# The update after the second layer of a graph network, in five chunks of 625 nodes on three engines

### Which function is being tuned?

```python
loop = jnp.arange(n)                      # the self loop: every node is its own neighbour
row, col = jnp.concatenate([row, loop]), jnp.concatenate([col, loop])
norm = dinv[row] * ew * dinv[col]
h = x @ W
out = segment_sum(h[row] * norm[:, None], col) + b
out = jax.nn.elu(out)
mu, var = out.mean(axis=0), out.var(axis=0)          # over the nodes
out = (out - mu) * rsqrt(var + EPS) * bn_gamma + bn_beta
m, v = out.mean(axis=-1), out.var(axis=-1)           # over the 128 columns
out = (out - m) * rsqrt(v + EPS) * ln_gamma + ln_beta
x = x + out
h = jnp.maximum(_layernorm(x, axis=-1), 0.0)         # the next layer's input
x = x + next_layer(h)
```

### What was edited?

The update stage works on five chunks of five windows (625 nodes). VectorE adds the two sums, ScalarE scales the rows, VectorE adds the bias and clips, ScalarE raises, VectorE joins the ELU, and TensorE adds up columns chunk by chunk. The ELU's -1 is folded into the column mean and the centring. The squares for the column variance are ScalarE's. In the normalising part, row sums come from accumulators of VectorE's operations (`accum_out`) and row variances from accumulators of ScalarE's squares, on one window of 128 columns at a time; the reciprocal deviations are applied as scalars of single rows. ScalarE writes the ReLU rows and the two roundings, and VectorE takes the rests, all in a software pipeline over the chunks. The layernorm's bias is added to X while TensorE sums squares. The self loop's rows are copied into the first sum at the start of the edge pass ahead, instead of a memset, and so need no addition. GpSimd's clearing of `acc` starts after the last chunk's join.

```diff
@@ -1194,11 +1194,15 @@
-            if kind != "attend":
+            if kind == "mlp":
                 v.memset(acc[:, :, :], 0.0).then_inc(cleared, 1)
+            if kind == "gcn":
+                v.tensor_copy(accw[0][:, :, 0:D], aux[:, :, :]).then_inc(cleared, 1)
+                v.memset(acc[:, 1, :], 0.0).then_inc(cleared, 1)
             dve.sem_inc(added, 4)
             if kind != "attend":
-                dve.wait_ge(cleared, 3 if kind == "mlp" else 2)
+                dve.wait_ge(cleared, 3)
...
+FIVE = 5
+fives = [slice(w, w + FIVE) for w in range(0, NW, FIVE)]
+row_sum, row_mean, row_var, row_std, row_rstd = (stat[:, i, :] for i in range(4, 9))
+out_sum, out_mean, out_var, out_std, out_rstd, out_shift = (stat[:, i, :] for i in range(9, 15))
+beside = lambda row: row.unsqueeze(1).broadcast_to([WN, FIVE, D])
...
-    link(v.tensor_tensor(h, accw[0][:, :, 0:D], accw[1][:, :, 0:D], ALU.add))
-    link(v.tensor_tensor(h, h, a, ALU.add))
-    link(v.tensor_tensor(h, h, over_windows(dinv), ALU.mult))
-    link(v.tensor_tensor(h, h, over_nodes(vecs[:, 0, :]), ALU.add))
-    v.tensor_scalar(a, h, 0.0, None, ALU.min).then_inc(elu_in, 1)
-    dve.wait_ge(elu_out, 1)
-    link(v.scalar_tensor_tensor(out=h, in0=h, scalar=0.0, in1=a, op0=ALU.max, op1=ALU.add))
-    v.tensor_scalar(h, h, -1.0, None, ALU.add).then_inc(col_in, 1)
+    def join(c):
+        v.tensor_tensor(H[:, fives[c], :], accw[0][:, fives[c], 0:D], accw[1][:, fives[c], 0:D], ALU.add).then_inc(joined, 1)
+    def clip(c):
+        a = aux[:, fives[c], :]
+        dve.wait_ge(scaled, c + 1)
+        link(v.tensor_tensor(a, a, beside(vecs[:, 0, :]), ALU.add))
+        v.tensor_scalar(H[:, fives[c], :], a, 0.0, None, ALU.min).then_inc(clipped, 1)
+    def make_elu(c):
+        h = H[:, fives[c], :]
+        dve.wait_ge(raised, c + 1)
+        v.scalar_tensor_tensor(out=h, in0=aux[:, fives[c], :], scalar=0.0, in1=h, op0=ALU.max, op1=ALU.add).then_inc(elu_made, 1)
+    for i in range(L + 2):
+        if i < L:
+            join(i)
+        if 1 <= i <= L:
+            clip(i - 1)
+        if i >= 2:
+            make_elu(i - 2)
     dve.wait_ge(summed, 1)
-    link(v.tensor_scalar(brow[:, 0, :], bank(0, WN, D), 1.0 / N, None, ALU.mult))
-    link(v.tensor_tensor(a, h, over_nodes(brow[:, 0, :]), ALU.subtract))
-    v.tensor_tensor(h, a, a, ALU.mult).then_inc(col_in, 1)
+    link(v.tensor_scalar(brow[:, 0, :], bank(0, WN, D), 1.0 / N, -1.0, ALU.mult, ALU.add))
+    for c in range(L):
+        v.scalar_tensor_tensor(out=aux[:, fives[c], :], in0=H[:, fives[c], :], scalar=-1.0, in1=beside(brow[:, 0, :]),
+                               op0=ALU.add, op1=ALU.subtract).then_inc(centred, 1)
+    link(v.tensor_tensor(X[:, :, :], X[:, :, :], over_nodes(vecs[:, 4, :]), ALU.add))
     dve.wait_ge(summed, 2)
...
-    link(v.tensor_tensor(a, a, over_nodes(brow[:, 3, :]), ALU.mult))
-    link(v.tensor_tensor(a, a, over_nodes(vecs[:, 2, :]), ALU.add))
-    normalise(dve, link, squared, rooted, 2, a)
-    link(v.tensor_tensor(a, a, over_windows(rstd), ALU.mult))
-    link(v.tensor_tensor(a, a, over_nodes(vecs[:, 3, :]), ALU.mult))
-    link(v.tensor_tensor(a, a, over_nodes(vecs[:, 4, :]), ALU.add))
-    link(v.tensor_tensor(X[:, :, :], X[:, :, :], a, ALU.add))
+    dve.wait_ge(centred, L)
+    def norm_columns(c):
+        a = aux[:, fives[c], :]
+        link(v.tensor_tensor(a, a, beside(brow[:, 3, :]), ALU.mult))
+        for w in range(fives[c].start, fives[c].stop):
+            last = v.scalar_tensor_tensor(out=aux[:, w, :], in0=aux[:, w, :], scalar=1.0, in1=vecs[:, 2, :], op0=ALU.mult,
+                                          op1=ALU.add, accum_out=row_sum[:, w:w + 1])
+        link(last)
+        v.tensor_scalar(row_mean[:, fives[c]], row_sum[:, fives[c]], -1.0 / D, None, ALU.mult).then_inc(rows_in, 1)
+    def norm_rows(c):
+        dve.wait_ge(rows_rooted, c + 1)
+        link(v.reciprocal(row_rstd[:, fives[c]], row_std[:, fives[c]]))
+        for w in range(fives[c].start, fives[c].stop):
+            last = v.scalar_tensor_tensor(out=aux[:, w, :], in0=aux[:, w, :], scalar=row_mean[:, w:w + 1], in1=vecs[:, 3, :],
+                                          op0=ALU.add, op1=ALU.mult)
+        link(last)
+        for w in range(fives[c].start, fives[c].stop):
+            last = v.scalar_tensor_tensor(out=X[:, w, :], in0=aux[:, w, :], scalar=row_rstd[:, w:w + 1], in1=X[:, w, :],
+                                          op0=ALU.mult, op1=ALU.add, accum_out=out_sum[:, w:w + 1])
+        link(last)
+        v.tensor_scalar(out_mean[:, fives[c]], out_sum[:, fives[c]], -1.0 / D, None, ALU.mult).then_inc(sums_in, 1)
+    def make_shift(c):
+        dve.wait_ge(sums_rooted, c + 1)
+        link(v.reciprocal(out_rstd[:, fives[c]], out_std[:, fives[c]]))
+        v.tensor_tensor(out_shift[:, fives[c]], out_mean[:, fives[c]], out_rstd[:, fives[c]], ALU.mult).then_inc(shifts_made, 1)
+    def take_high(c):
+        dve.wait_ge(high_out, c + 1)
+        v.tensor_tensor(aux[:, fives[c], :], H[:, fives[c], :], held3[:, fives[c], 0, :], ALU.subtract).then_inc(rest_made, 1)
+    def take_middle(c):
+        dve.wait_ge(middle_out, c + 1)
+        v.tensor_tensor(held3[:, fives[c], 2, :], aux[:, fives[c], :], held3[:, fives[c], 1, :], ALU.subtract)
+    for i in range(L + 4):
+        if i < L:
+            norm_columns(i)
+        if 0 <= i - 1 < L:
+            norm_rows(i - 1)
+        if 0 <= i - 2 < L:
+            make_shift(i - 2)
+        if 0 <= i - 3 < L:
+            take_high(i - 3)
+        if 0 <= i - 4 < L:
+            take_middle(i - 4)
     v.tensor_tensor(X[:, :, :], X[:, :, :], H[:, :, :], ALU.add)
...
-    pool.wait_ge(elu_in, 1)
+    pool.wait_ge(joined, L)
     pool.memset(acc[:, :, :], 0.0)
...
+    def scale_rows(c):
+        act.wait_ge(joined, c + 1)
+        for w in range(fives[c].start, fives[c].stop):
+            last = nc.scalar.activation(aux[:, w, :], H[:, w, :], ACT.Copy, scale=dinv[:, w:w + 1])
+        last.then_inc(scaled, 1)
+    def raise_rows(c):
+        act.wait_ge(clipped, c + 1)
+        nc.scalar.activation(H[:, fives[c], :], H[:, fives[c], :], ACT.Exp).then_inc(raised, 1)
+    for i in range(L + 1):
+        if i < L:
+            scale_rows(i)
+        if i >= 1:
+            raise_rows(i - 1)
+    for c in range(L):
+        act.wait_ge(centred, c + 1)
+        nc.scalar.activation(H[:, fives[c], :], aux[:, fives[c], :], ACT.Square).then_inc(squared, 1)
...
+    def spread_of(c, rows, mean_, var_, std_, made, rooted):
+        act.wait_ge(made, c + 1)
+        for w in range(fives[c].start, fives[c].stop):
+            last = nc.scalar.activation(H[:, w, :], rows[:, w, :], ACT.Square, bias=mean_[:, w:w + 1],
+                                        accum_out=var_[:, w:w + 1])
+        act_chain(last)
+        nc.scalar.activation(std_[:, fives[c]], var_[:, fives[c]], ACT.Sqrt, bias=eps[:, 0:1], scale=1.0 / D).then_inc(rooted, 1)
+    def make_rows(c):
+        act.wait_ge(shifts_made, c + 1)
+        for w in range(fives[c].start, fives[c].stop):
+            last = nc.scalar.activation(H[:, w, :], X[:, w, :], ACT.Relu, bias=out_shift[:, w:w + 1], scale=out_rstd[:, w:w + 1])
+        last.then_inc(rows_out, 1)
+        act.wait_ge(rows_out, c + 1)
+        act.copy(held3[:, fives[c], 0, :], H[:, fives[c], :]).then_inc(high_out, 1)
+    def make_middle(c):
+        act.wait_ge(rest_made, c + 1)
+        act.copy(held3[:, fives[c], 1, :], aux[:, fives[c], :]).then_inc(middle_out, 1)
+    for i in range(L + 3):
+        if i < L:
+            spread_of(i, aux, row_mean, row_var, row_std, rows_in, rows_rooted)
+        if 0 <= i - 1 < L:
+            spread_of(i - 1, X, out_mean, out_var, out_std, sums_in, sums_rooted)
+        if 0 <= i - 2 < L:
+            make_rows(i - 2)
+        if 0 <= i - 3 < L:
+            make_middle(i - 3)
...
-    for k in range(2):
-        pe.wait_ge(col_in, k + 1)
-        for w in range(NW):
-            last = nc.tensor.matmul(bank(k, WN, D), ones[0:WN, 0:WN], H[:, w, :], start=(w == 0), stop=(w == NW - 1))
+    for k, ready in enumerate((elu_made, squared)):
+        for c in range(L):
+            pe.wait_ge(ready, c + 1)
+            for w in range(fives[c].start, fives[c].stop):
+                last = nc.tensor.matmul(bank(k, WN, D), ones[0:WN, 0:WN], H[:, w, :], start=(w == 0), stop=(w == NW - 1))
         last.then_inc(summed, 1)
...
-    for i, h in enumerate(HALVES):
-        sp.wait_ge(done, i + 1)
-        move(sp, by_table(tab_x0)[:, h, :], H[:, h, :], stored)
-    sp.wait_ge(stored, 64)
+    for c in range(L):
+        sp.wait_ge(rows_out, c + 1)
+        move(sp, by_table(tab_x0)[:, fives[c], :], H[:, fives[c], :], stored)
+    sp.wait_ge(stored, 32 * L)
```

(48 more changed lines are left out.)

### What does the profiler show before the change?

The page is one execution under the profiler, slowest core; times in us unless marked ns, Lnnn a source line. Parts: engine busy times, 40 slices in busy tenths (PEclk is TensorE's granted clock), DMA queues, the critical chain, the costliest instruction groups (busy, mean ns, idle before and its releaser), DMA issues. The chain is left out here.

```text
span 4512.5 us, 126264 instructions
## 1 busy us (share of the span) xinstructions
PE 3358.7 (74%) x30703; PEld 2776.8 (62%) x30748; DVE 3325.1 (74%) x11460; ACT 1315.7 (29%) x6420; POOL 2969.7 (66%) x3315
## 2 busy tenths in 40 slices
PE   0377118888858888539998799969999488887786
PEld 0011006666645555439998799959998267776776
DVE  9999215445457777689998899979998666666666
ACT  0000004344324444212222322222222222222664
POOL 2777747777627777427776577747777277775654
PEclk9999657777675555569999899979999655555888
DMA  6111113333412222301123111121112355555332
GB/s 187 48 52 51 51 48 84 79 81 80 65 30 52 52 52 52 50 29 52 52 52 49 52 52 52 52 48 52 52 52 51 73 152 153 153 153 115 102 95 74
DMA packets 310291, 325.17 MB, mean 72 GB/s; under 512 B 112561, under 2 KB 255074, under 8 KB 310092
## 3 DMA queue, kind: packets, MB, share of 16 engines
q0 software_dynamic: 98496, 203.54, 19.3%
q1 hardware_dynamic: 211721, 120.77, 9.9%
HBM read 252.62 MB, written 71.46 MB: 72 GB/s over the span
## 5 line engine op out<-in xcount | busy, mean ns | idle before, releaser
L830 POOL DMA_INDIRECT hop_gbuf<-table,hop_slot x1122 | 1083.4, 966 | 511.6 <-issue 302.6
L830 POOL DMA_INDIRECT layer_gbuf<-table,layer_slot x880 | 836.9, 951 | 400.8 <-issue 201.5
L1037 PE MATMUL PS<-held,hop_nodes 125*128 125x128 bf16 x14850 | 930.7, 220 | 0.5 <-DVE hop_nodes L1226 0.5
L1037 PEld LDWEIGHTS PS<-held,hop_nodes 125*128 125x128 bf16 x14850 | 882.7, 98 | 10.0 <-DVE hop_nodes L1226 1.7
L1288 DVE TENSOR_TENSOR acc<-PS,acc 125x129 f32 (+3 forms) x2640 | 646.3, 284 | 273.4 <-issue 155.3
L830 POOL DMA_INDIRECT scores_gbuf<-tab_kv,scores_slot x440 | 433.6, 985 | 209.5 <-issue 120.4
L333 POOL DMA_INDIRECT dst_rows<-places_rowbuf,places_placebuf x416 | 423.0, 1017 | 207.8 <-issue 129.9
L918 ACT COPY hop_lt<-PS 96x256 bf16<-96x256 bf16 x660 | 242.8, 368 | 1034.7 <-PE PS L1054 990.4
L1112 PE MATMUL PS<-hop_hm,hop_S 128*125 128x129 f32 x2640 | 450.1, 294 | 67.2 <-DVE acc L1288 60.0
L1112 PE MATMUL PS<-layer_hm,layer_S 128*125 128x130 f32 (+1 forms) x1760 | 439.4, 394 | 70.4 <-DVE acc L1288 42.0
L1226 DVE TENSOR_SCALAR hop_nodes<-lines,node_id 125x384 bf16 (+1 forms) x1650 | 461.3, 332 | 11.9 <-PE PS L1037 6.6
(11 more groups left out here) (359 smaller groups left out, 6325.3 us busy)
## 6 DMA issues: line engine op xcount, KB each, us to landing
edge_v<-scores_gbuf SPq DMA_DIRECT2D x220, 128.0 KB, 1.8
attend_gbuf<-edge_v SPq DMA_DIRECT2D x220, 128.0 KB
hop_gbuf<-table,hop_slot POOLq DMA_INDIRECT x1122
dst_rows<-places_zeros SPq DMA_DIRECT2D x1, 14960.0 KB, 47.8
layer_rows<-dst_rows SPq DMA_DIRECT2D x220, 68.0 KB, 1.9
layer_gbuf<-table,layer_slot POOLq DMA_INDIRECT x880
places_rowbuf<-in_edge_attr_dram SPq DMA_DIRECT2D x51, 256.0 KB, 3.1
scores_gbuf<-tab_kv,scores_slot POOLq DMA_INDIRECT x440
```

Of the source, the lines that this page charges most:

```text
L830: pool.indirect_dma_start(out=gbuf[:, p, k, :], out_offset=None, in_=table, in_offset=bass.IndirectOffsetOnAxis(ap=slot[:, p, k:k + 1], ax ...
L1037: last = nc.tensor.matmul(local_at[:, b * P:(b + 1) * P], nodes[:, p, i, b * P:(b + 1) * P], held3[:, w0 + i, c, :], start=False, stop=(w0 ...
```

### What were the times without the change?

| what | us |
|---|---|
| median of 3 runs | 4508.06 (4507.22 to 4513.14) |
| profiled execution | 4514.2, span 4512.5 |
| VectorE busy over the span | 3325.1 (74%) |
| ScalarE busy over the span | 1315.7 (29%) |
| `update1`: VectorE's first operation starts | 1884.65 |
| `update1`: first column sums wanted by VectorE (L1526) | 1917.34 |
| `update1`: second column sums wanted (L1530) | 1932.09 |
| `update1`: the normalising starts (L1534) | 1934.07 |
| `update1`: last operation of VectorE (L1543) starts, 3.49 us | 1989.46 |
| first operation of the next edge pass | 1993.74 |

### What was expected?

VectorE was taken to bound the kernel where the change acts. Gains of 15 + 5 + 10 = 30 us, less 2 us for semaphore round trips, left 4480 us, likely between 4467 and 4491.

### Did it help?

Change in run time: -0.65%.

The changed kernel took 4480.26 us (median of 6 runs, 4476.71 to 4483.56) against 4508.42 us of the kernel before (4507.18 to 4513.86): a ratio of 0.9935, 95% interval 0.9922 to 0.9948, or 28.2 us less, with 23.4 to 35.2 us inside the interval. Its profiled execution took 4482.96 us, with a span of 4481.3 us.

What follows compares the result with a forecast made beforehand.

Steps and rivals of the forecast that it cites:

- The prediction's opening: Update stage before, 108.3 us: VectorE bounds it with full-width passes; ScalarE and TensorE take turns in between instead of working beside it.
- The total: Whole kernel: 30 us gained in the update stage, 2 us taken off for semaphore round trips, leaving 4480 us.
- Up to the first column sums: Update stage's first part: 32.7 us falls to about 18 us with chunks on VectorE, ScalarE and TensorE, gaining 15 us.
- The second sums: Update stage's second part: 14.8 us falls to about 9.5 us, TensorE starting after about 2 us, gaining 5 us.
- The root and reciprocal: Update stage, root and reciprocal: they keep their 2 us.
- The normalising part: Last part of the update stage: 58.9 us falls to about 49 us, gaining 10 us.
- VectorE's work: Last part of the stage: 7.7 us per chunk, 38.5 us for five, plus the 3.49 us residual pass.
- filling and draining the hand-over: Last part of the stage: fill and drain of the five-step hand-over between engines add 6 to 8 us.
- ScalarE's work: Last part of the stage: 50 squares at 0.45 us, 25 row outputs at 0.3 us, casts and roots, about 40 us.
- The three full passes that the prediction let vanish: Last part of the stage: row sums come with accumulators and three full VectorE passes vanish.
- The self loop: Laying it into the sum swaps a memset for a copy and half a memset, about even, while the gathers run on.
- The strongest way to a slower kernel: ScalarE's alternating functions reload tables some 40 times at 1.28 us, 51 us, giving 4531 us; chance of slower 0.02.

### Why was the prediction nearly right in its total and wrong in one term?

**The main cause of the gain is that work moved from VectorE to ScalarE and that ScalarE, TensorE and VectorE now work at once, chunk by chunk.** VectorE's busy time in the update stage fell from 87.6 to 66.4 us, ScalarE's rose from 18.4 to 56.6, and the stage went from 108.3 to 83.5 us. The moved work alone loses: with all of the change's operations but a single chunk, VectorE was busy for 55.0 us and the stage still took 117.8 us, and the kernel 4516.85 us against 4511.46 beside it. There VectorE waited twice 10.14 us for ScalarE's squares with row sums, which took one row of 128 columns after the other. Chunks alone were not run, but the trace of the kernel before bounds them: VectorE was busy for 87.6 of 108.3 us, so its old passes in chunks could gain 20.7 us at most, and in the normalising part next to nothing, as it was busy for 57.7 of 58.9 us there. The prediction's opening, that ScalarE and TensorE take turns with VectorE in the stage before, holds for the first two parts and not for the normalising one.

**The total.** The prediction said 4480 us, in a range of 4467 to 4491, and the kernel took 4480.26. The closeness is partly luck. The stage was forecast to fall from 108.3 to about 80 us and fell to 83.5, so 3.5 us of the forecast gain did not come there. The 3.3 us between its gain of 24.9 us, from one trace of each kernel, and the 28.2 us between the medians are within the noise: 19 runs of the kernel before lay between 4505.63 and 4518.86 us.

**Up to the first column sums: the term that was wrong.** The prediction had about 18 us, for VectorE's passes with ScalarE's beside them and matmuls that follow chunk by chunk. It took 23.8 us, so this part gained 8.8 us and not 15. GpSimd's memset of the accumulator, 5.76 us, had been put right behind the last join, and VectorE's next one-operand clip took 5.40 us instead of 0.49. With the memset moved behind the first centred chunk, the clip took 0.49 us and this part 16.8 us, close to the forecast; VectorE's passes came to 13.85 us where the prediction had 13.5. Before, the memset had started while VectorE was waiting for the exponentials and met only a two-operand pass, which still took 3.49 us. The prediction has no term for GpSimd's memset; what it missed is that an engine off the path stopped the one on it.

The Trainium skill has this rule (SBUF — State Buffer, Who interferes with whom): a one-operand `tensor_scalar` can run in a mode that uses two ports, one of them shared with GpSimd, and "Whoever issues first gets the shared pair for the whole instruction; the other **fully blocks**". The trace agrees: the clip began 0.71 us behind the memset and ended 0.35 us after it. The page also says that a VectorE instruction with two SBUF inputs contends with a GpSimd instruction that reads SBUF and not with one that only writes it. The traces agree: the centring and the pass over X ran beside the moved memset at their usual 3.77 and 3.48 us.

**TensorE's clock was no term of the sum, and it went with a difference of some 4 us between two traces.** With the memset at its place in the change, TensorE had a granted clock of 0.51 in the first part and 0.82 in the second. With the memset later it was 0.68 and 1.00, the second sums' 50 matmuls took 5.72 us instead of 7.39, and the two parts together were 8.7 us shorter where the clip had lost 4.9 us. The stall of 5.13 us in TensorE's work is one candidate, but no run parts it from chance: the second chunk's ten matmuls, which came before the stall, already took 1.88 us in the one trace and 2.50 in the other.

**The second sums**, a start after about 2 us and then TensorE's own matmuls, were forecast at 9.5 us and took 9.48. The forecast took TensorE's 7.4 us from the trace before, and the new stretch had 7.39; that the clock stood no higher in it than before was not argued for, and with the memset later it did, so the match is partly luck. The root and reciprocal kept their 2.0 us.

**The normalising part** was forecast at 49 us and took 48.2, and two terms of that were off and cancelled. VectorE's work was put at 42 us (five chunks of 7.7 and the last pass) and came to 38.7; filling and draining the hand-over was put at 6 to 8 us, and VectorE stood idle for 9.5. ScalarE's work was put at about 40 us and came to 39.1, again out of two sizes that cancelled: its squares with row sums followed each other every 0.39 us, not 0.45, and its ReLU rows every 0.40 us, not 0.3. The three full passes that the prediction let vanish are too few: VectorE makes 7 full-width passes there where it had made 16.

**The self loop.** Copying its rows into the sum instead of clearing the whole sum was forecast to be even in the edge pass, and was: by itself, it left that stretch at 567.1 us against 567.35 and took one pass of 3.5 us out of the stage.

**The strongest way to a slower kernel did not come.** It was that ScalarE would reload its tables some 40 times at 1.28 us and bring the kernel to 4531 us. ScalarE loaded them twice in the stage, as before, though Square, Sqrt, Relu and casts alternated through five chunks. The Trainium skill says why (ScalarE: Activation LUTs, Table sets: the hidden batching unit): functions load in sets, and cheap ones such as relu and copy lie in every set. The trace agrees, with one load of 1.28 us ahead of the first Exp and one ahead of the first Sqrt; all exponentials come before the first root.

### What carries over to other kernels?

Where one engine's full-width passes make up a stage behind a barrier, move part of the passes to another engine and cut the stage into chunks that the engines hand on. The first without the second lost time here, and the second alone can gain no more than the engine's waits in the old stage. Run the kernel with a single chunk beside it to see what the overlap is worth. Price each engine's share by the rate of its small operations, then add the fill and the drain. Look at what GpSimd does meanwhile even when it is far from the critical path: here its memset cost nothing beside VectorE's two-operand passes and 4.9 us beside a one-operand `tensor_scalar`.

### What did the runs show of the hardware that was not expected?

- A GpSimd memset of 5.76 us stretched a VectorE `tensor_scalar` over 640 elements a partition from 0.49 to 5.40 us, to 0.35 us past the memset's own end, while two-operand float32 passes beside such a memset kept their times.
- The granted clock of TensorE rose at different points of the same work: ten float32 matmuls, behind the same ten, took 1.88 us in one trace and 2.50 in another, and later 50 such matmuls took 5.72 us at a granted clock of 1.00 in the first and 7.39 us in the second. A difference of that size between two single traces is not by itself the effect of an edit.
- ScalarE rows of 128 columns follow each other every 0.39 us with a sum into an accumulator and every 0.40 us as ReLU with a bias and a scale of each row, but about every 0.29 us as a plain scaled copy (25 in 7.41 us in the kernel with a single chunk).
